# Receptance and decay of one sequence in PSUM, two scans per tile, eight additions per step on GpSimd

**Trace summary.** One profiled execution on the slowest core, in us unless ns is written; L12 is line 12 of the kernel. 1 busy time (PEld: TensorE's weight loads), 2 busy tenths in 40 slices (PEclk: granted clock), 3 DMA queues, 4 the chain that ended last, 5 costly groups with the idle time before them and its releaser, 6 DMA issues. The chain is left out here.

```text
span 1354.0 us, 20358 instructions
## 1 busy us (share of the span) xinstructions
PE 1255.8 (93%) x7360; PEld 921.2 (68%) x7360; DVE 1238.5 (91%) x1059; ACT 668.2 (49%) x1331; POOL 689.9 (51%) x516
## 2 busy tenths in 40 slices
PE   4999699999999999999999999999999998997766
PEld 3988567686867777676777868677776856674423
DVE  3599999999999999899999999999999998999921
ACT  2433354554646355364646545463555545344443
POOL 0365565655555555555555565555556555566400
PEclk9999799999999999999999999999999998998788
DMA  6486564746456474965647566664646554566310
GB/s 227 127 254 158 152 175 123 192 123 182 131 147 184 135 195 124 276 192 146 188 135 199 162 193 169 180 171 142 185 107 190 139 151 127 159 174 176 93 55 14
DMA packets 256661, 215.06 MB, mean 159 GB/s; under 512 B 107185, under 2 KB 240433, under 8 KB 254257
## 3 DMA queue, kind: packets, MB, share of 16 engines
q1 hardware_dynamic: 204336, 191.75, 50.1%
q10 hardware_dynamic: 52224, 22.02, 6.3%
HBM read 176.99 MB, written 36.70 MB: 158 GB/s over the span
## 5 line engine op out<-in xcount | busy, mean ns | idle before, releaser
L605 POOL TENSOR_TENSOR ring<-key,v_rep 128x888 f32<-128x888 f32 x256 | 545.3, 2130 | 7.9 <-DMA v_rep<-v_chan 7.8
L965 DVE TENSOR_TENSOR_SCAN ring<-ps_d,ring 128x896 f32<-128x896 f32 x256 | 515.5, 2014 | 2.0 <-POOL ring L605 2.0
L603 POOL COPY ring<-s 128x8 f32<-128x8 f32 x256 | 156.0, 609 | 577.1 <-DVE ring L972 472.1
L972 DVE TENSOR_TENSOR ring<-ring,rec 128x896 f32<-128x896 f32 x256 | 286.9, 1121 | 5.2 <-ACT rec L1312 2.3
L675 PE MATMUL ps_m<-lor,lora 128*128 128x224 f32 x640 | 143.9, 369 | 14.2 <-ACT lor L1312 8.0
L675 PEld LDWEIGHTS ps_m<-lor,lora 128*128 128x128 f32 x640 | 118.1, 193 | 37.7 <-ACT lor L1312 15.7
L723 PE MATMUL ps_w<-ring,con 128*32 128x224 f32 x2048 | 121.8, 361 | 14.1 <-DVE ring L972 13.9
L635 PE MATMUL ps_x<-w_o,o_ch 128*112 128x512 f32 x256 | 116.1, 607 | 5.1 <-DVE o_ch L1020 5.1
L626 PE MATMUL ps_x<-xk,w_fk 128*128 128x224 f32 x512 | 104.4, 364 | 13.0 <-DVE xk L1030 13.0
L635 PE MATMUL ps_x<-w_fv,kk 128*112 128x512 f32 x256 | 112.7, 593 | 3.2 <-ACT kk L1312 3.2
L1312 ACT ACT_TABLE_LOAD x81 | 103.9, 1283 | 19.4 <-PE ps_x L635 6.8
(11 more groups left out here) (80 smaller groups left out, 1579.8 us busy)
## 6 DMA issues: line engine op xcount, KB each, us to landing
v_rep<-v_chan SPq DMA_DIRECT2D x1024, 112.0 KB, 2.7
v_chan<-v_x ACTq DMA_DIRECT2D x16, 448.0 KB, 4.8
v_head<-v_x ACTq DMA_DIRECT2D x32, 224.0 KB, 7.0
v_bh<-v_head SPq DMA_DIRECT2D x16, 448.0 KB, 3.7
g_mid<-gate ACTq DMA_DIRECT2D x16, 448.0 KB, 3.0
gate<-g_mid SPq DMA_DIRECT2D x16, 448.0 KB, 3.6
o_head<-o_bh SPq DMA_DIRECT2D x16, 448.0 KB, 3.1
o_ch<-o_head SPq DMA_DIRECT2D x16, 448.0 KB, 4.0
```

Of the source, the lines that this page charges most:

```text
L603: nc.gpsimd.tensor_copy(tile_of(i)[:, :, :, 0], s0[p][:, :, b, jp * PAIR:(jp + 1) * PAIR]).then_inc(kv_done, 1)
L605: nc.gpsimd.tensor_tensor(tile_of(i)[:, :, :, 1:T], over_pair(key[p], b, 0, T - 1), v_rep[:, n % VRING].rearrange("p q (j t) -> p q j t", ...
L965: nc.vector.tensor_tensor_scan(state, decay, state, 0.0, ALU.mult, ALU.add).then_inc(scanned, 1)
L972: tt(tile_of(i), tile_of(i), over_pair(rec[parity(s)], i // PER_SEQ, 0, T), ALU.mult).then_inc(read_done, 1)
```

**Timings so far.**

| what | value |
|---|---|
| median of 3 runs | 1359.72 us (1359.62 to 1362.1) |
| the profiled execution's own time | 1355.83 us |
| its span | 1354.0 us |
| TensorE matmul busy | 1255.8 us (93%) |
| VectorE busy | 1238.5 us (91%) |
| ScalarE busy | 668.2 us (49%) |
| GpSimd busy | 689.9 us (51%) |
| granted TensorE clock, mean | 0.977 |

**Reference program.**

```python
xxx = tanh((xa + sx * maa_x) @ maa_w1)              # lora_in, lora
xm = xa[:, :, None] + sx[:, :, None] * (maa_stack + xxx @ maa_w2)   # five mixes: k, w, v, r, g
w = exp(-exp(time_decay + tanh(xw @ td_w1) @ td_w2))
r, k, v, g = xr @ Wr.T, xk @ Wk.T, xv @ Wv.T, silu(xg @ Wg.T)
def step(s, rkvw):
    a = k_t[..., :, None] * v_t[..., None, :]
    out = einsum('bhi,bhij->bhj', r_t, u * a + s)
    return a + w_t[..., :, None] * s, out
x1 = x + groupnorm(out) * g @ Wo.T
xk2, xr2 = xc + sx2 * ffn_maa_k, xc + sx2 * ffn_maa_r   # xc: layer norm of x1
return x1 + sigmoid(xr2 @ Wfr.T) * (square(relu(xk2 @ Wfk.T)) @ Wfv.T)
```

**Change tried.** The ring's tiles have the state's column outside the channel group. The decay of one sequence (448 columns, one bank of PSUM) is used by two scans of half a tile each. The receptance of one sequence is copied to a bank of PSUM by ScalarE (`rec_out`, two per step) and read from there by VectorE. GpSimd's outer products lose the wait on the reads. Eight additions of 128x896 per step (five mixes, the low-rank input, the two inputs of the second block) go from VectorE to GpSimd. The orders of the pieces on all engines' queues are written anew.

```diff
-        ring = sb("ring", P, RING, CH, PAIR, T)
+        ring = sb("ring", P, RING, PAIR, CH, T)
...
-        ps_d = ctx.enter_context(nc.psum_tensor("ps_d", [P, 1024], F32))
-        decay = ps_d[:, 0:W4]
-        decay_jt = decay.rearrange("p (q j t) -> p q j t", q=CH, j=PAIR)
+        ps_d = ctx.enter_context(nc.psum_tensor("ps_d", [P, 512], F32))
+        ps_r = ctx.enter_context(nc.psum_tensor("ps_r", [P, 512], F32))
+        decay, rec_b = ps_d[:, 0:CH * T], ps_r[:, 0:CH * T]
...
         @block.gpsimd
         def _(pool):
-            for s in range(STEPS):
-                p = parity(s)
-                for i in range(UNITS):
...
-                    if n >= RING:
-                        pool.wait_ge(summed, (n - RING) // 2 + 1)
-                    if n >= 2:
-                        pool.wait_ge(read_done, n - 1)
...
+            def kv(s, i):
+                b, jp, n = i // PER_SEQ, i % PER_SEQ, s * UNITS + i
+                key_b = over_pair(key[parity(s)], b, 0, T - 1)
...
+                if n >= RING:
+                    pool.wait_ge(summed, (n - RING) // 2 + 1)
+                nc.gpsimd.tensor_copy(tile_of(i)[:, :, :, 0], s0[parity(s)][:, :, b, jp * PAIR:(jp + 1) * PAIR].rearrange("p q j -> p j q")).then_inc(kv_done, 1)
+                pool.wait_ge(v_rep_in[n % VRING], 16 * CH * (n // VRING + 1))
+                nc.gpsimd.tensor_tensor(tile_of(i)[:, :, :, 1:T], key_b,
+                                        v_rep[:, n % VRING].rearrange("p q (j t) -> p j q t", t=T)[:, :, :, 0:T - 1],
+                                        ALU.mult).then_inc(kv_done, 1)
+            def mix_add(s, n):
+                pool.wait_ge(mix_read, nth(MIX, s, n + 1))
+                nc.gpsimd.tensor_tensor(by_seq(xm[n % 2][:, :]), by_seq(xm[n % 2][:, :]), now(xa), ALU.add).then_inc(xm_ready, 1)
+            def c_key_in(s):
+                pool.wait_ge(xk_parts, nth(1, s, 1))
+                nc.gpsimd.tensor_tensor(xk[:, 0:W4], xk[:, 0:W4], o_ch[:, :], ALU.add).then_inc(xk_ready, 1)
...
+            def slot(s):
+                do(mix_add, s + 1, 0)
+                do(kv, s, 1)
+                do(c_key_in, s - 2)
+                do(kv, s, 2)
+                do(kv, s, 3)
+                do(mix_add, s + 1, 1)
+                do(kv, s, 4)
+                do(mix_add, s + 1, 2)
+                do(kv, s, 5)
+                do(kv, s, 6)
+                do(kv, s, 7)
+                do(kv, s, 8)
+                do(mix_add, s + 1, 3)
+                do(c_receptance_in, s - 2)
+                do(kv, s, 9)
+                do(kv, s, 10)
+                do(mix_add, s + 1, 4)
+                do(kv, s, 11)
+                do(lora_in_add, s + 2)
+                do(kv, s, 12)
...
             def scan(s, i):
...
-                state = tile_of(i).rearrange("p q j t -> p (q j t)")
-                nc.vector.tensor_tensor_scan(state, decay, state, 0.0, ALU.mult, ALU.add).then_inc(scanned, 1)
+                for j in range(PAIR):
+                    state = tile_of(i)[:, j].rearrange("p q t -> p (q t)")
+                    ins = nc.vector.tensor_tensor_scan(state, decay, state, 0.0, ALU.mult, ALU.add)
+                ins.then_inc(scanned, 1)
             def read(s, i):
-                if i == 0:
-                    dve.wait_ge(rec_ready, nth(2, s, 2))
+                if i % PER_SEQ == 0:
+                    dve.wait_ge(rec_spread, nth(NB, s, i // PER_SEQ + 1))
                 dve.wait_ge(scanned, nth(UNITS, s, i + 1))
-                tt(tile_of(i), tile_of(i), over_pair(rec[parity(s)], i // PER_SEQ, 0, T), ALU.mult).then_inc(read_done, 1)
+                tile = tile_of(i).rearrange("p j q t -> p j (q t)")
+                tt(tile, tile, rec_b.unsqueeze(1).broadcast_to([P, PAIR, CH * T]), ALU.mult).then_inc(read_done, 1)
...
         # ScalarE
-                act_on(decay_jt[:, :, :, 1:T], over_pair(wdec[parity(s)], b, 0, T - 1), ACT.Copy).then_inc(decay_ready, 1)
+                act_on(decay.rearrange("p (q t) -> p q t", q=CH)[:, :, 1:T], wdec[parity(s)][:, :, b, 0:T - 1], ACT.Copy).then_inc(decay_ready, 1)
+            def rec_out(s, b):
+                act.wait_ge(rec_ready, nth(2, s, 2))
+                if b:
+                    act.wait_ge(read_done, nth(UNITS, s, PER_SEQ))
+                else:
+                    earlier(act, s, 1, read_done, UNITS, UNITS)
+                act_on(rec_b.rearrange("p (q t) -> p q t", q=CH), rec[parity(s)][:, :, b, :], ACT.Copy).then_inc(rec_spread, 1)
```

More of the change, by code:

```diff
@@ L423, in opening @@
                 do(load_x, 0)
+                do(load_wa, 0, 1)
+                do(load_con, 0)
+                do(load_pa, 0)
                 do(load_att, 0)
+                do(load_wc, 0, 1)
+                do(load_lora, 0)
+                do(load_pc, 0)
+                do(load_wa, 0, 3)
+                do(load_x, 1)
+                do(load_wa, 0, 2)
                 do(load_wa, 0, 0)
-                do(load_pa, 0)
-                do(load_con, 0)
-                do(load_lora, 0)
+                do(load_wc, 0, 3)
                 do(load_att, 1)
-                do(load_wa, 0, 1)
                 do(load_s0, 0)
[L432 to L436, removed]
                 do(load_v, 0, 0)
-                do(load_pc, 0)
+                do(load_wc, 0, 2)
                 do(load_v, 0, 1)
+                do(load_x, 2)
                 do(load_v, 0, 2)
@@ new lines, in opening @@
+                do(load_u, 0)
+                do(load_pg, 0)
+            def slot(s):
+                do(weights, s - 2, 7)
+                do(weights, s - 2, 9)
+                do(load_v, s - 1, 6)
+                do(load_v, s - 1, 7)
+                do(load_gate, s - 2)
+                do(weights, s - 1, 3)
+                do(load_v_bh, s - 1)
+                do(load_v, s - 1, 8)
+                do(weights, s - 2, 14)
+                do(load_v, s - 1, 9)
+                do(weights, s - 1, 5)
+                do(load_att, s + 1)
+                do(load_v, s - 1, 10)
+                do(load_s0, s)
+                do(store_o, s - 2)
+                do(load_v, s - 1, 11)
+                do(load_o, s - 2)
+                do(load_v, s - 1, 12)
+                do(weights, s - 1, 6)
+                do(load_v, s - 1, 13)
+                do(store_x, s - 3)
+                do(load_v, s - 1, 14)
+                do(load_ffn, s - 2)
@@ L482, in slot @@
                 do(load_v, s, 5)
[L483 to L493, removed]
             def closing():
+                do(load_v_bh, 13)
+                do(load_gate, 12)
+                do(load_v, 13, 6)
                 do(load_s0, 14)
+                do(weights, 12, 7)
+                do(load_v, 13, 7)
+                do(load_v, 13, 8)
                 do(store_o, 12)
-                do(weights, 13, 5)
-                do(weights, 14, 3)
+                do(load_ffn, 12)
                 do(load_o, 12)
+                do(weights, 12, 9)
+                do(load_att, 15)
+                do(load_v, 13, 9)
                 do(load_v, 13, 10)
+                do(load_v, 13, 11)
                 do(store_x, 11)
-                do(load_v, 13, 11)
                 do(load_v, 13, 12)
                 do(load_v, 13, 13)
+                do(load_v, 13, 14)
                 do(load_residual, 12)
-                do(load_v, 13, 14)
                 do(load_v, 13, 15)
                 do(load_v, 14, 0)
-                do(load_ffn, 12)
                 do(load_v, 14, 1)
+                do(weights, 14, 7)
                 do(load_v, 14, 2)
+                do(weights, 13, 3)
                 do(load_v, 14, 3)
-                do(load_ffn, 13)
-                do(weights, 14, 8)
                 do(load_v, 14, 4)
@@ L520, in closing @@
                 do(load_v, 14, 7)
+                do(weights, 14, 9)
+                do(load_v, 14, 8)
+                do(weights, 13, 5)
+                do(load_v, 14, 9)
                 do(load_v_bh, 14)
-                do(weights, 14, 5)
-                do(load_v, 14, 8)
-                do(load_v, 14, 9)
+                do(weights, 13, 14)
                 do(load_v, 14, 10)
+                do(load_v, 14, 11)
+                do(store_o, 13)
+                do(load_s0, 15)
+                do(weights, 12, 14)
+                do(load_v, 14, 12)
+                do(weights, 13, 9)
                 do(load_gate, 13)
-                do(store_o, 13)
-                do(weights, 14, 12)
                 do(weights, 13, 10)
[L530 to L533, removed]
                 do(load_o, 13)
-                do(load_v, 14, 12)
                 do(store_x, 12)
+                do(weights, 14, 8)
+                do(load_ffn, 13)
+                do(load_residual, 13)
                 do(load_v, 14, 13)
-                do(load_residual, 13)
                 do(load_v, 14, 14)
@@ L546, in closing @@
                 do(load_v, 15, 5)
-                do(load_gate, 14)
+                do(load_v_bh, 15)
```

(324 more changed lines are left out.)

183 lines of the change are left out of this document (62 added, 121 removed).

**After the run.** Run time stayed within half a per cent, down by 0.3%.

The changed kernel takes 1356.2 us (median of 20 runs, 1353.66 to 1358.18) against 1360.72 us before (20 runs, 1356.31 to 1364.05): ratio 0.997, 95% interval 0.996 to 0.9979. That is 4.5 us faster, where 29 us were forecast. The execution profiled before (1355.83 us) was at the fast end of its kernel's runs and the one profiled after (1358.01 us) at the slow end of its own, so the two traces differ by 2.2 us the other way; they are used for where time sits, not for the total.

A forecast was written before the change was run, and what follows sets the result against it. The prediction took VectorE and TensorE as both full in the long stretch, with TensorE the bound alone after the change. Recovered TensorE idle time of 8, 12 and 9 us, 29 us, took 1359.7 to about 1330 us, range 1302 to 1358.

The forecast's parts named there:

- VectorE set the pace only in two stretches: At 100 to 180 and 1200 to 1260 us VectorE is 98 to 100% busy while TensorE idles.
- 8 were forecast: At 100 to 180 us, 8 us of TensorE's 12.2 us of idle time were to be recovered.
- 9 were forecast: At 1200 to 1260 us, 9 us of TensorE's 14.0 us of idle time were to be recovered.
- 12 of the 17.9 idle us in the long stretch would come back: At 260 to 1200 us, 12 us of TensorE's 17.9 us of idle time were to be recovered.
- VectorE would fall to 1130 us: Over the kernel, VectorE's busy time falls by about 110 us, from 1238 to 1130, leaving TensorE the bound alone.
- The split of each scan into two: On VectorE, 256 second scans cost at most about 0.12 us each, or 30 us in all.
- a source in PSUM changes the reads little: VectorE's reads keep their elements; moving one source to PSUM was expected to change little.
- GpSimd takes the additions at about 2.13 us, 275 us in all, without starving the scans: GpSimd takes each addition at about 2130 ns, some 275 us more; outer products run ahead, so scans shouldn't starve.
- The feared slower side: Additions queue on GpSimd behind outer products waiting for TensorE's sums, so TensorE waits: about 1395 us; chance of slower 0.15.

**Why the change gave 4.5 us and not 29.**

**The main cause.** With the outer products free of the reads, one of them starts 0.09 us ahead of VectorE's addition of the residual in each steady slot (a slot is one turn of the pipelined loop); that addition has both sources in SBUF and stands still until the outer product ends. It takes 3.06 us instead of 1.31. ScalarE's statistics and, behind them in its queue, the tanh that TensorE's next mix product needs start that much later, and TensorE, which before had waited for this tanh in only 2 of 12 slots, idles 1.6 us in each. With that one outer product made to wait until the addition was over, and nothing else changed, the kernel took 1336.6 us, a ratio of 0.9795 to the kernel before (0.9769 to 0.982) where the change alone has 0.997 (0.996 to 0.9979). Between the medians this collision of the two instructions costs 19.6 us, four times what was left of the gain.

The Trainium skill's page "SBUF — State Buffer", section "SBUF: two separate sides", says that a VectorE instruction with two SBUF inputs and a GpSimd instruction that reads SBUF exclude each other for the whole instruction, and that whichever starts first makes the other wait. The trace agrees: the addition ends 1.08 us after the outer product does, and the copy behind it takes 1.19 us instead of 0.19.

**That VectorE set the pace only in two stretches, 100 to 180 and 1200 to 1260 us, and TensorE in the long one, 260 to 1200 us.** The traces bear this out. At 100 to 180 us TensorE's idle time fell by 5.1 us (8 were forecast) with VectorE still full, and the opening up to the first output projection got 5.2 us shorter. At 1200 to 1260 us it fell by only 1.6 us where 9 were forecast; the part from the last steady step to the end got 4.0 us shorter. In the long stretch VectorE's busy time fell from 923.0 to 860.0 us, and the 12 steps there did not get shorter.

**That 12 of the 17.9 idle us in the long stretch would come back.** This is the step that failed: it put at nothing what the freed outer products hold up. The idle time there rose to 28.2 us, by the collision, and the 12 steps took 950.9 us against 939.5 before. With the collision away they took 933.8 us, 5.7 less than before, in single traces; the one before lies 4.9 us under its kernel's median, so by how much 12 was too many stays open. TensorE was then busy 926.1 of the 940 us, and a wait of 0.4 to 0.5 us per slot for the decay's tanh was there before, after and with the collision away. In all, the kernel with the collision away took 26.7 us less than the kernel before as it ran beside it (1336.6 against 1363.2 us): most of the 29 us was there to be had, and the collision took it.

**That VectorE would fall to 1130 us.** It fell to 1150.5. The split of each scan into two cost 11.9 us of busy time (527.4 less 515.5), not 30. The prediction left out what the freed GpSimd does to VectorE's remaining instructions with two sources in SBUF: the residual additions grew by 21.9 us and the bonus products by 12.2. The first of these leads to TensorE's wait. The second does not: with the one outer product held back the bonus products still took 27.3 us and the gain came all the same. A sum of busy times could not tell the two apart.

**That a source in PSUM changes the reads little.** By its own duration, yes: 1121 ns before, 1075 after. But it is what makes the reads free of GpSimd. With the receptance read from SBUF and all else as changed, the reads took 1557 ns and the kernel 1422.7 us, in a single run.

**That GpSimd takes the additions at about 2.13 us, 275 us in all, without starving the scans.** Right: 2.05 us for a mix, 262 us for all 128, and no scan waited for it. GpSimd's busy time rose by less, from 689.9 to 847.9 us, as the small copies of the first state fell from 156.0 to 78.2 us. The feared slower side, that additions reach TensorE late from GpSimd's queue, did not occur in the steady slots, where the list of TensorE's waits has none for GpSimd. It did occur once the outer products were tied to the reads again, for another reason than the feared one: GpSimd waited 450.9 us in the long stretch for VectorE's reads, and only 1.7 for TensorE's sums. TensorE then waited 56 us there for the second block's receptance input from GpSimd, and the kernel took 1639.3 us. In these orders of the queues, free outer products are thus what makes the additions affordable, and what causes the collision.

Another explanation was VectorE's new wait of 2.6 us per slot for the receptance copy. It is not what took the gain: with the one outer product held back and this wait in place (27.9 us in the long stretch), the kernel took 1336.6 us. With the receptance also copied earlier, the wait fell to 0.3 us, and the kernel took 1338.9 us; but VectorE then waited 24.7 us elsewhere that it had not before, so a VectorE that waits less in all was not tried.

**What to carry to other kernels.**

When a semaphore between VectorE and GpSimd is taken away, look for what else it kept apart: list VectorE's remaining instructions with both sources in SBUF, and ask which of them starts a chain that TensorE covers only just. Such an instruction can be worth a wait on the other engine, if that engine has slack; here one wait per slot on GpSimd, 63% busy, gave 19.6 us. And where the bound engine is already 98% busy, count its waits per slot before promising its idle time: here 17.9 us of idle time gave back 5.7 even without the collision, by the traces.

**What was not expected of the hardware.**

An instruction can be very small and still be held: `sta<-sta`, 112 partitions by 2 elements with its sources in SBUF, takes 0.16 us in a step where GpSimd is quiet and up to 2.0 us where an outer product began 0.1 us before it. Its mean was 1583 ns before the change and 1002 after:

```profile
L1046 DVE SCALAR_TENSOR_TENSOR sta<-sta 112x2 f32<-112x2 f32 x16 | 16.0, 1002 | 0.5
```

The second scan per tile was cheap: two scans of 448 elements take 2 times 1070 ns with their ends overlapping, 2.06 us, where one of 896 took 2.01.
